# Expert rows added to the residual on their own, through six gather buffers

### What is the reference?

```python
x = x + attention(xn) + ffn(xn)

# inside ffn: T = 2048 tokens, 32 experts, top K = 4, at most CAP = 128 tokens an expert
w_topk, sel = jax.lax.top_k(probs, K)
valid = pos < CAP                       # pos: place of the token in its expert's queue
y = jnp.einsum('ecf,efh->ech', jax.nn.silu(g) * u, w_down)
wv = w_topk.reshape(-1)[order] * valid
gath = y[sorted_e, jnp.minimum(pos, CAP - 1)]
out = jnp.zeros((T, H)).at[tok].add(gath * wv[:, None])
sh = jax.nn.silu(x @ sw_gate) * (x @ sw_up) @ sw_down
out = out + jax.nn.sigmoid(x @ w_shared_gate) * sh
return inp + out
```

### What was edited?

The sums of the gathered rows leave `mix` and become a function of their own, `combine(t)`. Tiles 0 to 3 are combined after block 1's shared hidden layer, tiles 4 to 9 and 10 to 15 one by one behind the six pieces of the hidden layers of blocks 2 and 3. `mix` then adds the shared sums and the attention's output, and the store of a pair of tiles waits for `mix`. There are six row buffers in place of three.

```diff
--- before.py
+++ after.py
@@ -941,7 +941,8 @@
     spread_ok = sem("spread_ok")
     norm_ok = sem("norm_ok")
 
-    gathered = [sem(f"gathered{i}") for i in range(3)]
+    ROWS = 6
+    gathered = [sem(f"gathered{i}") for i in range(ROWS)]
     ro_ps = sem("ro_ps")
     ro_ok = sem("ro_ok")
     att_ps = sem("att_ps")
@@ -952,7 +953,7 @@
     sh_ps = sem("sh_ps")
     sh_ok = sem("sh_ok")
     mix_step = sem("mix_step")
-    tile_ok = sem("tile_ok")
+    comb_ok = sem("comb_ok")
     stored = sem("stored")
 
     qm, km = v["q_mem"], v["k_mem"]
@@ -979,7 +980,7 @@
     NF = len(FCH)
     shid = v["prob"][0:FCH[0], :, :, :].rearrange("p a b n -> p (a b) n")
 
-    rows = [qm[:, 1024 * i:1024 * (i + 1)].rearrange("p (k h) -> p k h", k=TOPK) for i in range(3)]
+    rows = [qm[:, 1024 * i:1024 * (i + 1)].rearrange("p (k h) -> p k h", k=TOPK) for i in range(ROWS)]
     ro = den[0][:, 0:N]
     out_v = v["out"].rearrange("b s h -> (b s) h").rearrange("(t p) h -> p t h", p=P)
 
@@ -1121,9 +1122,11 @@
             turns(sp, run)
             store(EXPERTS - 2, 2)
             store(EXPERTS - 1, 3)
-            for t in range(TILES):
-                sp.wait_ge(tile_ok, t + 1)
-                sp.dma_start(out_v[:, t, :], res[:, t, :]).then_inc(stored, 16)
+            for n in range(TILES // 2):
+                sp.wait_ge(comb_ok, 2 * n + 2)
+                sp.wait_ge(att_ok, n + 1)
+                for t in (2 * n, 2 * n + 1):
+                    sp.dma_start(out_v[:, t, :], res[:, t, :]).then_inc(stored, 16)
             sp.wait_ge(stored, 16 * TILES)
 
         @block.gpsimd
@@ -1138,12 +1141,12 @@
             for i in range(2):
                 pool.wait_ge(y_out[i], 16 * EXPERTS // 2)
             for t in range(TILES):
-                if t >= 3:
-                    pool.wait_ge(tile_ok, t - 2)
+                if t >= ROWS:
+                    pool.wait_ge(comb_ok, t - ROWS + 1)
                 for k in range(TOPK):
-                    pool.indirect_dma_start(out=rows[t % 3][:, k, :], out_offset=None, in_=v["slot_y"],
+                    pool.indirect_dma_start(out=rows[t % ROWS][:, k, :], out_offset=None, in_=v["slot_y"],
                                             in_offset=bass.IndirectOffsetOnAxis(ap=slot[:, k, t:t + 1], axis=0),
-                                            bounds_check=SLOTS, oob_is_err=False).then_inc(gathered[t % 3], 16)
+                                            bounds_check=SLOTS, oob_is_err=False).then_inc(gathered[t % ROWS], 16)
 
         @block.scalar
         def _(act):
@@ -1235,7 +1238,7 @@
                 ins.then_inc(mix_step, 1)
                 dve.wait_ge(mix_step, steps[0])
 
-            def shared_hidden(b):
+            def shared_hidden(b, tiles=()):
                 for f in range(NF):
                     i = NF * b + f
                     n = FCH[f]
@@ -1247,6 +1250,18 @@
                         dve.wait_ge(sh_ps, 2 * (b - 1))
                     dve.tensor_tensor(shid[0:n, NF * (b % 2) + f, :], ssilu[i % 2][0:n, :],
                                       psum[0:n, shared_bank(b, f) + 1, :], ALU.mult).then_inc(shid_ok, 1)
+                    if f < len(tiles):
+                        combine(tiles[f])
+
+            def combine(t):
+                dve.wait_ge(gathered[t % ROWS], 16 * TOPK * (t // ROWS + 1))
+                for k in range(TOPK):
+                    ins = dve.scalar_tensor_tensor(res[:, t, :], rows[t % ROWS][:, k, :], wsel[:, k, t:t + 1],
+                                                   res[:, t, :], ALU.mult, ALU.add)
+                    if k == TOPK - 1:
+                        ins.then_inc(comb_ok, 1)
+                    else:
+                        link(ins)
 
             def hidden_out(e, r, drained):
                 dve.wait_ge(hidT_ps, e + 1)
@@ -1270,6 +1285,7 @@
                 for i in range(2):
                     n = 2 * b + i
                     dve.wait_ge(sh_ps, n + 1)
+                    dve.wait_ge(comb_ok, 2 * n + 2)
                     for t in range(2):
                         tile = 2 * n + t
                         last = dve.scalar_tensor_tensor(res[:, tile, :], psum[:, 6 + i, HID * t:HID * (t + 1)],
@@ -1279,23 +1295,16 @@
                     r2 = res[:, 2 * n:2 * n + 2, :].rearrange("p t h -> p (t h)")
                     dve.wait_ge(att_ps, n + 1)
                     dve.tensor_tensor(r2, r2, psum[:, 5, :], ALU.add).then_inc(att_ok, 1)
-                    dve.wait_ge(att_ok, n + 1)
-                    for t in range(2):
-                        tile = 2 * n + t
-                        dve.wait_ge(gathered[tile % 3], 16 * TOPK * (tile // 3 + 1))
-                        for k in range(TOPK):
-                            ins = dve.scalar_tensor_tensor(res[:, tile, :], rows[tile % 3][:, k, :], wsel[:, k, tile:tile + 1],
-                                                           res[:, tile, :], ALU.mult, ALU.add)
-                            if k == TOPK - 1:
-                                ins.then_inc(tile_ok, 1)
-                            else:
-                                link(ins)
 
             shared_hidden(0)
             turns(dve, run)
             hidden_out(EXPERTS - 1, 3, True)
-            for b in range(1, BLK):
-                shared_hidden(b)
+            shared_hidden(1)
+            for t in range(4):
+                combine(t)
+            mix(0)
+            for b in range(2, BLK):
+                shared_hidden(b, range(6 * b - 8, 6 * b - 2))
                 mix(b - 1)
             mix(BLK - 1)
```

### Where does the old version spend its time?

The page is one execution under the profiler, slowest core; times in us unless marked ns, Lnnn a source line. Parts: engine busy times, 40 slices in busy tenths (PEclk is TensorE's granted clock), DMA queues, the critical chain, the costliest instruction groups (busy, mean ns, idle before and its releaser), DMA issues. The chain is left out here.

```text
span 761.7 us, 10672 instructions
## 1 busy us (share of the span) xinstructions
PE 675.9 (89%) x3148; PEld 296.9 (39%) x3148; DVE 459.1 (60%) x659; ACT 371.1 (49%) x767; POOL 240.6 (32%) x237
## 2 busy tenths in 40 slices
PE   2676875999999999899999999999889999999970
PEld 1333541223323223223223223335666646474750
DVE  6834789788888888768888883013323323434433
ACT  2471341577777777667777777862233320101000
POOL 7238123987777000000000000002223161717171
PEclk9898896799999999999999999999999999999995
DMA  8389423843706024051140600037999821306297
GB/s 261 143 219 217 113 75 79 143 144 102 206 16 107 7 48 66 3 91 23 34 80 1 112 1 2 1 64 191 279 262 286 252 87 35 117 25 114 32 93 83
DMA packets 77925, 80.22 MB, mean 105 GB/s; under 512 B 12217, under 2 KB 71508, under 8 KB 76146
## 3 DMA queue, kind: packets, MB, share of 16 engines
q1 hardware_dynamic: 70642, 66.70, 35.4%
q0 software_dynamic: 6144, 12.61, 9.3%
q10 hardware_dynamic: 1088, 0.26, 0.2%
HBM read 53.97 MB, written 29.36 MB: 109 GB/s over the span
## 5 line engine op out<-in xcount | busy, mean ns | idle before, releaser
L312 DVE TENSOR_REDUCE mx<-psum 128x1 f32<-128x1024 f32 x263 | 309.9, 1218 | 72.7 <-PE psum L297 71.8
L408 ACT ACTIVATE prob<-psum 128x512 f32<-128x512 f32 x512 | 265.3, 603 | 87.2 <-PE psum L373 84.9
L297 PE MATMUL psum<-k_mem,q_mem 96*128 96x512 bf16 x526 | 200.4, 396 | 23.2 <-DVE mx L312 14.6
L373 PE MATMUL psum<-q_mem,k_mem 98*128 98x512 bf16 x512 | 192.9, 386 | 2.9 <-issue 2.8
L397 PE MATMUL psum<-prob,v_stack 128*32 128x512 f32 x1024 | 138.5, 610 | 0.7 <-ACT prob L408 0.7
L373 PEld LDWEIGHTS psum<-q_mem,k_mem 98*128 98x128 bf16 x512 | 48.9, 98 | 160.7 <-ACT prob L408 115.7
L1135 POOL COPY k_mem<-wide 128x1024 f32<-128x1024 f32 x8 | 8.3, 1035 | 274.7 <-DMA wide<-k_mem 274.7
L202 PE MATMUL psum<-xfT,sw_gu 128*118 128x512 f32 (+2 forms) x208 | 86.6, 561 | 3.1 <-DVE mx L312 1.2
L1144 POOL DMA_INDIRECT q_mem<-slot_y,slot x64 | 64.9, 1014 | 70.3 <-DVE res L1287 49.0
L297 PEld LDWEIGHTS psum<-k_mem,q_mem 96*128 96x128 bf16 x526 | 51.4, 101 | 81.2 <-DVE mx L312 27.1
L1248 DVE TENSOR_TENSOR prob<-k_mem,psum 118x512 f32<-118x512 f32 (+1 forms) x24 | 16.4, 687 | 94.5 <-ACT k_mem L1178 94.5
(11 more groups left out here) (155 smaller groups left out, 544.0 us busy)
## 6 DMA issues: line engine op xcount, KB each, us to landing
k_mem<-k_parts SPq DMA_DIRECT2D x54, 128.0 KB, 7.3
q_mem<-in_L_ffn_w_gate_dram SPq DMA_DIRECT2D x16, 352.0 KB, 4.1
q_mem<-in_L_ffn_w_up_dram SPq DMA_DIRECT2D x16, 352.0 KB, 4.9
q_mem<-in_L_ffn_w_down_dram SPq DMA_DIRECT2D x16, 352.0 KB
v_stack<-v_wide SPq DMA_DIRECT2D x9, 512.0 KB, 9.6
slot_x<-prob SPq DMA_DIRECT2D x8, 512.0 KB
v_wide<-v_stack SPq DMA_DIRECT2D x16, 256.0 KB, 3.5
q_mem<-slot_x SPq DMA_DIRECT2D x16, 256.0 KB, 3.6
```

The source lines that it names most:

```text
L297: ins = pe.matmul(psum[:, bank + kh, :], q_stack[0:SROWS, mod % 3, j, P * qt:P * (qt + 1)], k_stack[0:SROWS, mod % 3, j, N * kh:N * (kh + ...
L312: dve.tensor_reduce(mx[:, w:w + 1], pair, AX.X, ALU.max).then_inc(mbank_free, 1)
L373: pe.matmul(psum[:, 4 + (off + u) % SBANKS, :], k_stack[0:KROWS, buf, j, P * kt:P * (kt + 1)], q_stack[0:KROWS, buf, j, N * qh:N * (qh + 1 ...
L408: act.activation(prob[:, (off * STEPS + s) % 3, j, :], psum[:, 4 + (off + u) % SBANKS, :], ACT.Exp, scale=SCALE).then_inc(exp_done, 1)
```

### How long did it take before?

| what | value |
|---|---|
| time, median of 3 | 765.47 us (764.85 to 768.13) |
| span of the profiled execution, first to last instruction | 761.7 us |
| TensorE busy | 675.9 us, 89% of the span |
| VectorE busy | 459.1 us, 60% |
| ScalarE busy | 371.1 us, 49% |
| GpSimd busy | 240.6 us, 32% |
| mean granted TensorE clock | 0.954 |

### What did the forecast say?

TensorE was taken to set the end: its finish at 737.4 us, the 0.7 us attention add and stores of 2.1 plus 0.4 us give span 740.6 us, 21 less than 761.7; off 765.47 that is 744.5 us, range 742.5 to 749.

### Faster or slower?

The edit saved 2.8% of the run time.

The changed kernel takes 746.59 us (median of 4 runs); the kernel before, run beside it, 765.16 us (4 runs). The ratio is 0.9715, 95% interval 0.9671 to 0.9758: faster. One of the four executions of the changed kernel (754.84 us) was slow; the median contains it, the ratio is taken from the fast ones alone.

A forecast was written before the change was run, and what follows sets the result against it.

The forecast's parts named there:

- TensorE sets the end, at a span of 740.6 us.: Last stage: gathers and row sums hidden, TensorE ends at 737.4 us, span 740.6 us, 21 us less than 761.7.
- TensorE's two waits: Last stage: VectorE's late hidden pieces hold TensorE for 0.43 and 0.47 us; without them it ends at 737.4 us, not 738.3.
- what follows TensorE: End of the span: attention add of 0.7 us, then two stores taking one store's 2.1 us and some 0.4 us more.
- GpSimd issues a gather each 1.3 us and tile 15 is out by about 700 us.: Last stage's gathers: 5.2 us a tile, six tiles out by about 648 us, tile 15 by about 700 if GpSimd never waits.
- Granting tiles 11 to 15 some 7 us each, tile 15 lands at about 711 us, hidden.: Late gathers drain slowly, landing at about 711 us; VectorE wants tile 15 near 707, but mixing waits for TensorE until about 715.
- The rival, that the gathers themselves are the limit.: From tile 6 each lands 11.9 us behind the one before, tile 15 at 767 us; time about 780 us; slower by over 0.5%: 0.02.

### Why was the prediction right, with one term too small?

The prediction was 744.5 us, 21 us under the median before. The last stage, from the shared expert's first gate and up matmul after the experts to the end of the span, shortened from 148.9 to 127.5 us, by 21.4 us, and the time came to 746.59 us, ratio 0.9715 (0.9671 to 0.9758).

**The main cause.** Before, a row buffer was freed only when its tile had everything added, which waits for TensorE's shared product of that tile. With three buffers the last tiles' gathers were therefore issued while TensorE finished and behind it, up to 746.7 us with TensorE's last matmul at 738.3 us, and 23.4 us passed between that matmul and the end. After the change the last gather is issued by 704.6 us and 3.4 us pass. That is 20.0 us; 1.4 us more come from TensorE itself, which no longer waits for VectorE at the start of blocks 2 and 3. Either way of starting the gathers earlier gives most of it: six buffers alone, with the row sums left in the mix, shortened the last stage by 17.8 us; the sums on their own, with three buffers, by 15.6 us. The two overlap, and do not add up.

**"TensorE sets the end, at a span of 740.6 us."** Right. On the scale of the trace before, where the stage starts 3.6 us earlier, the measured span ends at 740.3 us. Two misses cancel in part: removing TensorE's two waits gave 1.4 us where their idle time of 0.9 us had been counted, and what follows TensorE took 3.4 us where 3.2 was counted.

**"GpSimd issues a gather each 1.3 us and tile 15 is out by about 700 us."** Right: 701 us on that scale, with 0.6 us of waiting for VectorE in all.

**"Granting tiles 11 to 15 some 7 us each, tile 15 lands at about 711 us, hidden."** This is the step that failed, in the start of the backlog and not in its price. Tile 15 landed at 715.9 us on that scale (719.4 us in its own trace), nearly 5 us later. Five tiles of 7 us before 711 us put tile 10's landing at 676 us, as if it were not yet late; it landed at 679.9 us on that scale. From tile 9 to tile 15 the tiles landed 6.6 to 7.8 us apart, tile 10 already 7.0 us behind tile 9. With tile 10's gathers, issued from 673.5 us on, the DMA engines went from 56% busy (670 to 675 us) to 87% (675 to 680 us). So 3.9 us of the miss are the backlog's earlier start; the price of the five tiles behind it, 7.2 us each instead of 7, gives the other 1.0. Gathers issued from 689 us on took 10.7 to 15.8 us to land.

That the landing was hidden held, but in part by luck: the mix behind tile 15 ended 0.9 us before TensorE needed it. On the prediction's numbers that mix would have run from 715 to 716.6 us, 3.7 us ahead. How near this was to a wait of TensorE is seen with the sums on their own and three buffers: there tile 15 landed about 5 us later in the stage, TensorE waited 2.99 us for the mix behind it, and the last stage took 133.4 us instead of 127.5.

**The rival, that the gathers themselves are the limit.** It is wrong for this change but not idle. It would have had tiles land 11.9 us apart from tile 6 on; after this change the tiles from 9 on landed at most 7.8 us apart. Tokens that found no place with an expert all read one zero row. There are 8192 choices for 4096 places, and an expert's queue fills in the order of the tokens, so late tiles should hold most of them; no run counted them. When they read different rows instead, every gather landed within 3.5 us, and the old kernel's last stage lost 9.4 of its 148.9 us. The slow landing was thus a good part of the tail before; the change hides it and does not remove it. With it removed in the changed kernel the stage stayed at 127.6 us, and with it removed and only three buffers it took 128.0 us: the three further buffers pay for the slow landing.

The Trainium skill, "DMA: Bandwidth & Descriptors", section "Latency and other measured facts", gives HBM access as 0.2 us on average and 2 us at high load. Load, taken as bytes moved, does not explain the landing here: in the 36 us from 676 us the gathers that landed late in the changed kernel ran beside 87 GB/s, and those with the rows spread, which landed within 3.7 us, beside 95 GB/s. In that stretch only the rows read differ.

### What carries over to other kernels?

- Ask of each buffer that feeds the end of a kernel which event frees it, and whether that event really needs the buffer. Here one sum that could stand by itself was ordered behind a product that it did not need, and that set when the last transfers began.
- A second buffer and a freer order can be two cures for the same wait. Run each alone before counting both.
- Count the backlog of a queue from the first transfer that lands slower than it is issued, not from the last few, and compare it with the slack of what waits behind it.
- Let reads that count for nothing name different rows: spreading them over rows with a weight of zero shortened the old kernel's last stage by 9.4 us.

### What did the runs show of the hardware?

- Gathers in which many partitions read one and the same DRAM row keep the DMA engines busy without moving more: in the changed kernel 86% busy at 87 GB/s, and 32% at 95 GB/s with the rows spread. The longest time from issue to landing went from 15.8 us to 3.7 us.
- With the sums on their own and three buffers, a wait of 2.99 us of TensorE, after steady work at a granted clock of 1.00 (715 to 725 us), was followed by a clock of 0.65 over the next 4 us and 0.92 over the 4 us behind them; eight matmuls took 5.29 us instead of 3.60 and the four ahead of them 0.1 us more, so 1.8 us came on top of the wait. Of the two levels, 1.2 and 2.4 GHz, the records thus mix the lower one in. The Trainium skill, "TensorE: Matmul & The Clock Gate", section "What's actually happening", lists these two states, the lower one for an idle or cold engine; the trace agrees, with a mean between 0.5 and 1 in both stretches.
